# Probabilities of an attention head turned two tiles per DMA transpose, with four slots for their 16-bit halves, in a fused decoder layer

## The diff under test

`prob16` gets four slots, one per tile of a head. One DMA transpose turns two tiles, so that a head needs two issues (after its second and its fourth tile) instead of four; ScalarE's wait before it writes a half is now on the transpose of the same pair one head earlier. The 16-bit rows of the values share a buffer with those of the second layer norm, and the context's rows share one with the normalized rows, which makes the memory for the two new slots; the context is then loaded in slot 0 of its own batch. The context's transposes and products move one step earlier. At the seam of two batches the third layer-norm transpose writes another PSUM bank, so it and the fourth wait for other things than the one before them. VectorE's work on the values is spread over four steps. In the first batch the values' product moves to slot 0, items use the accumulator banks, and the preparation of the feed-forward scales moves from slots 0 to 1 to slot 2.

```diff
     KEY_SPLIT = 10
+    VALUES_AT = {(1, 1): 0, (1, 2): 1, (1, 3): 2, (2, 0): 3}
...
             xwT = [w[:].rearrange("p (a c) d -> p a c d", a=2) for w in pair("xwT", [P, 2 * CC, HD])]
-            ctx_sb = sb("ctx_sb", [P, NT, C])
             ctxT = wd0
...
             kf, vf = hn[:, 0, :], hn[:, 1, :]
+            ctx_sb = hn[:, 2:4, :].rearrange("p a n -> p (a n)").rearrange("p (t c) -> p t c", t=NT)
             xq = pair("xq", [P, S])
             xk = pair("xk", [P, S])
-            l2_rows = sb("l2_rows", [P, 2, 2, S], F16)
             wq_st = sb("wq_st", [P, 2, KC, HD])
...
             prob = sb("prob", [P, 2, S])
-            prob16 = sb("prob16", [P, 2, 2, S], F16)
+            prob16 = sb("prob16", [P, NT, 2, S], F16)
             turned16 = sb("turned16", [P, 2, NT, 2 * NT, P], F16)
...
-            ITEM_AT = {(0, 0): KEY, (1, 0): VALT, (1, 3): CTX, (2, 0): CTX + 1, (2, 1): XQ, (2, 2): XK}
-            EVICT_AT = {(0, 1): KEY, (0, 2): KEY_SPLIT, (1, 1): VALT, (2, 0): CTX, (2, 1): CTX + 1, (2, 2): XQ, (2, 3): XK}
-            ITEM_BANK = [ps_q] * 6 + [ps_pv] * 4 + [ps_q]
-
-            def item_at(b, s, j, last):
+            ITEM_AT = {(0, 0): KEY, (1, 0): VALT, (1, 2): CTX, (1, 3): CTX + 1, (2, 0): XQ, (2, 1): XK}
+            EVICT_AT = {(0, 1): KEY, (0, 2): KEY_SPLIT, (1, 1): VALT, (1, 3): CTX, (2, 0): CTX + 1, (2, 1): XQ, (2, 2): XK}
+            ITEM_BANK = [ps_q, ps_q, ps_pv, ps_q, ps_q, ps_q] + [ps_pv] * 4 + [ps_q]
+
+            def item_bank(n, first):
+                return (acc[0], acc[1], acc[2], acc[3], acc[0], acc[1])[n - KEY] if first and KEY <= n <= XK \
+                    else ITEM_BANK[n]
+
+            def item_at(b, s, j, first, last):
...
                     return None if last else (b + 1, j)
+                if first and s < 2 and j in (0, 3) and (s, j) != (1, 3):
+                    return {(0, 0): (b, KEY), (0, 3): (b, VALT)}.get((s, j))
                 return (b, ITEM_AT[s, j]) if (s, j) in ITEM_AT else None
...
                         sp.wait_ge(xm_mm, START + b * NT)
-                        turned = turned_cross[:, j]
+                        turned = turned_cross[:, j - 1:j + 1]
                     else:
                         sp.wait_ge(pv_mm, prior(b, H, h))
-                        turned = turned16[:, h % 2, j]
-                    sp.dma_start_transpose(turned, prob16[:, j % 2].rearrange("p a n -> p (a n)"))\
-                      .then_inc(p_turned[j], 16)
+                        turned = turned16[:, h % 2, j - 1:j + 1]
+                    sp.dma_start_transpose(turned.rearrange("p t k n -> p (t k) n"),
+                                           prob16[:, j - 1:j + 1].rearrange("p t a n -> p (t a n)"))\
+                      .then_inc(p_turned[j // 2], 16)
...
                         tile = owner(b, s, 2 if j == 0 else 1, H + 1, first)
-                        if tile:
+                        if tile and j % 2 == 0:
                             turn_probabilities(*tile, (j - 1) % NT, last and tile[0] == b)
...
                             load_wo(*owner(b, s, 2, H, first))
-                        if j == 0 and s == 2:
+                        if j == 1 and s == 2:
                             sp.wait_ge(v_split, b + 1)
...
                             sp.dma_start_transpose(v16[:].rearrange("p a c d -> p (a c) d"),
-                                                   v_rows[:].rearrange("p a n -> p (a n)")).then_inc(v_turned, 16)
-                        if j == 2 and s == 4 and not last:
-                            sp.wait_ge(item_mm, START + b * ITEMS + CTX + 2)
-                            sp.dma_start(ctx_sb[:], ctx_dram[b + 1]).then_inc(ctx_loaded, 16)
+                                                   v_rows.rearrange("p a n -> p (a n)")).then_inc(v_turned, 16)
+                        if j == 1 and s == 0:
+                            sp.wait_ge(item_mm, START + b * ITEMS + LN1 + NT)
+                            sp.dma_start(ctx_sb, ctx_dram[b]).then_inc(ctx_loaded, 16)
                         if j == 3 and 4 <= s < 4 + NT and not last:
...
                     elif n == VALT:
-                        pe.wait_ge(q_lo_made, START + b * H + 1)
+                        if not first:
+                            pe.wait_ge(q_lo_made, START + b * H + 1)
                         for c in range(KC):
...
                             pe.wait_ge(at_lo_made, START + b * H)
-                        else:
+                        elif not first:
                             pe.wait_ge(item_lo, split_count(b, n - 1))
...
-                def attend(b, h, half):
+                def attend(b, h, half, last):
                     if half == 0:
-                        for t in range(NT):
+                        for t in range(2):
                             pe.wait_ge(p_turned[t], turn_count(b, h))
                         pe.wait_ge(at_lo_made, START + b * H + h)
+                        if h == H - 2 and not last:
+                            pe.wait_ge(item_lo, split_count(b + 1, 2))
                         if h == 0:
...
                             project(*out_head, j)
-                        if item_at(b, s, j, last):
-                            n = item_at(b, s, j, last)[1]
+                        if item_at(b, s, j, first, last):
+                            n = item_at(b, s, j, first, last)[1]
                             if n == LN1:
                                 pe.wait_ge(q_lo_made, START + b * H + H)
-                            elif n < KEY:
-                                pe.wait_ge(item_lo, split_count(b + 1, n - 1))
-                            item(*item_at(b, s, j, last), ITEM_BANK[n])
+                            elif n == 1:
+                                pe.wait_ge(item_lo, split_count(b + 1, 0))
+                            elif n == 2:
+                                pe.wait_ge(at_lo_made, START + b * H + H - 2)
+                            elif n == 3:
+                                pe.wait_ge(item_lo, split_count(b + 1, 1))
+                            item(*item_at(b, s, j, first, last), item_bank(n, first), first)
                         if j == 2 and not first and CROSS_AT <= s < CROSS_AT + NT:
...
                             cross_product(b - 1, s - CROSS_AT, ps_pv, False)
-                    if s == 2 and first:
-                        for n in range(3):
-                            pe.wait_ge(scales_scaled, n + 1)
-                            for c in range(4):
-                                mm = pe.transpose(acc[n][:, c * P:(c + 1) * P], scale_cols[:, n, c * P:(c + 1) * P],
-                                                  ident[:])
-                            mm.then_inc(scales_mm, 1)
+                        if s == 3 and j == 1 and first:
+                            turn_scales()
...
                 for n in range(NT):
-                    item(0, n, acc[n])
+                    item(0, n, acc[n], True)
                 turn_cross_weights()
...
                     act.wait_ge(rinv_scaled, tiles_before(b, h, j + 1))
-                    if j > 1:
-                        act.wait_ge(p_turned[j - 2], turn_count(b, h))
-                    elif h or not (isinstance(b, int) and b == 0):
-                        act.wait_ge(p_turned[j + 2], turn_count(b, h - 1))
-                    act.activation(prob16[:, j % 2, 0, :], prob[:, j % 2, :], ACT.Copy,
+                    if h or not (isinstance(b, int) and b == 0):
+                        act.wait_ge(p_turned[j // 2], turn_count(b, h - 1))
+                    act.activation(prob16[:, j, 0, :], prob[:, j % 2, :], ACT.Copy,
                                    scale=rinv14[:, h % 2, j:j + 1]).then_inc(p_hi16_made, 1)
...
-                def values_scale(b):
+                def values_part(b, part):
...
                     n = b * 4
-                    dve.wait_ge(item_pre, START + b * 2 + 2)
-                    dve.tensor_reduce(v_max[:], vf, AX.X, ALU.max)
-                    dve.tensor_reduce(v_min[:], vf, AX.X, ALU.min, negate=True).then_inc(v_prepared, 1)
-                    dve.wait_ge(v_prepared, n + 1)
-                    dve.tensor_scalar(v_max[:], v_max[:], v_min[:], SMALLEST, ALU.max, ALU.max).then_inc(v_prepared, 1)
-                    dve.wait_ge(v_prepared, n + 2)
-                    dve.tensor_scalar(v_max[:].bitcast(I32), v_max[:].bitcast(I32), EXPONENT, None, ALU.bitwise_and)\
-                       .then_inc(v_prepared, 1)
-                    dve.wait_ge(v_prepared, n + 3)
-                    dve.tensor_scalar(v_factor[:].bitcast(I32), v_max[:].bitcast(I32), -1.0, 268.0 * ONE,
-                                      ALU.mult, ALU.add)
-                    dve.tensor_scalar(v_back[:].bitcast(I32), v_max[:].bitcast(I32), -28.0 * ONE, None, ALU.add)\
-                       .then_inc(v_prepared, 1)
-
-                def values_split(b):
-
-                    dve.wait_ge(v_prepared, b * 4 + 4)
```

(116 more changed lines are left out.)

## The computation

```python
x = x + attn(layernorm(x))    # 16 heads: softmax(q k^T / sqrt(128)) v, then Wo; k and v shared by the heads
x = x + xattn(layernorm(x))   # key and query from ctx (4, 512, 256); attention (512 x 512) times layernorm(x)
x = x + ffn(layernorm(x))     # 512 -> 4096 -> 512, weights as 4-bit codes with scales, gelu(gate) * up
```

## The kernel as it stood

| | |
|---|---|
| time, median of 3 | 1926.47 us (1924.2 to 1931.36) |
| the profiled execution | 1929.77 us, span 1928.0 us |
| granted TensorE clock, mean | 0.996 |
| PE busy | 1854.2 us (96%) |
| DVE busy | 1227.6 us (64%) |
| ACT busy | 792.7 us (41%) |
| PE busy from 0 to 60 us | 40.27 us |
| PE busy from 110 to 850 us | 366.42 + 330.45 = 696.87 of 740 us |
| PE busy from 940 us to the end | 983.97 of 988.00 us |

### One profiled run, no edit

One profiled execution on the slowest core, in us unless ns is written; L12 is line 12 of the kernel. 1 busy time (PEld: TensorE's weight loads), 2 busy tenths in 40 slices (PEclk: granted clock), 3 DMA queues, 4 the chain that ended last, 5 costly groups with the idle time before them and its releaser, 6 DMA issues.

```text
span 1928.0 us, 25931 instructions
## 1 busy us (share of the span) xinstructions
PE 1854.2 (96%) x8256; PEld 1152.3 (60%) x8256; DVE 1227.6 (64%) x2510; ACT 792.7 (41%) x1499; POOL 329.3 (17%) x310
## 2 busy tenths in 40 slices
PE   5999989999999999988999999999999999999999
PEld 4766666666666666564655555555555555555555
DVE  6767887687867788776755555555555555555543
ACT  4766666565756667563322222222222222222221
POOL 2322122121322123221111111111111111111100
PEclk8999999999999999999999999999999999999999
DMA  6887678565866568872111121112111211121102
GB/s 130 162 151 143 121 144 169 131 128 110 174 133 127 119 137 158 128 127 63 55 42 52 50 62 36 49 49 65 33 51 49 63 37 50 50 59 41 49 19 87
DMA packets 449157, 173.66 MB, mean 90 GB/s; under 512 B 370985, under 2 KB 423977, under 8 KB 449065
## 3 DMA queue, kind: packets, MB, share of 16 engines
q1 hardware_dynamic: 449064, 172.57, 41.6%
HBM read 79.44 MB, written 4.98 MB: 44 GB/s over the span
## 4 chain that ended last, share of the span: by engine, by line
PE 53%; DVE 0%; issue 0%; ACT 0%
PE bank L199 18%; PE bank L201 17%; PE bank L200 17%; PE bank L400 0%; DVE x L1513 0%; DVE act_buf L1498 0%; DVE inter_lo L1506 0%; ACT inter_hi L1451 0%
## 5 line engine op out<-in xcount | busy, mean ns | idle before, releaser
L1441 ACT ACTIVATE act_buf<-bank,row_now 128x512 f32<-128x512 f32 x128 | 87.9, 687 | 477.0 <-PE bank L201 477.0
L1125 DVE SCALAR_TENSOR_TENSOR prob<-prob,rinv 128x512 f16<-128x512 f32 x272 | 224.5, 825 | 75.7 <-ACT prob L976 74.8
L976 ACT ACTIVATE prob<-prob,rinv 128x512 f16<-128x512 f32 x272 | 196.0, 720 | 133.3 <-DMA turned<-prob 82.7
L372 POOL TENSOR_TENSOR dq_w<-dq_turned,scale_cols 128x512 f32<-128x512 f16 x90 | 105.9, 1176 | 827.8 <-DMA dq_turned<-dq_codes 786.5
L966 ACT ACTIVATE prob<-bank,neg_max 128x512 f32<-128x512 f32 x272 | 185.9, 684 | 107.2 <-DVE neg_max L1131 102.3
L199 PE MATMUL bank<-wd_hi,inter_hi 128*128 128x512 f32 x512 | 224.6, 439 | 0.8 <-DVE x L1513 0.8
L1498 DVE SCALAR_TENSOR_TENSOR act_buf<-bank,row_now,act_buf 128x512 f32<-128x512 f32 x128 | 95.9, 750 | 189.7 <-PE bank L201 189.7
L1451 ACT ACTIVATE inter_hi<-act_buf 128x512 fp32r<-128x512 f32 x128 | 80.9, 632 | 303.6 <-DVE act_buf L1498 303.6
L1131 DVE TENSOR_REDUCE neg_max<-bank 128x1 f32<-128x512 f32 x272 | 186.1, 684 | 24.2 <-PE bank L201 22.8
L201 PE MATMUL bank<-wd_hi,inter_lo 128*128 128x512 f32 x512 | 200.3, 391 | 0.0
L200 PE MATMUL bank<-wd_lo,inter_hi 128*128 128x512 f32 x512 | 199.0, 389 | 0.0
(11 more groups left out here) (178 smaller groups left out, 3688.2 us busy)
## 6 DMA issues: line engine op xcount, KB each, us to landing
scale_cols<-scales_T SPq DMA_DIRECT2D x96, 256.0 KB
wq_st<-in_L_attn_Wq_dram SPq DMA_DIRECT2D x64, 256.0 KB, 3.2
wo_st<-in_L_attn_Wo_dram SPq DMA_DIRECT2D x64, 256.0 KB, 3.0
turned<-prob SPq DMA_TRANSPOSE x260, 3.1
x<-in_x_dram SPq DMA_DIRECT2D x16, 256.0 KB, 3.3
packed<-L_ffn_gate_W_packed_dram SPq DMA_DIRECT2D x16, 256.0 KB, 2.9
packed<-n_L_ffn_up_W_packed_dram SPq DMA_DIRECT2D x16, 256.0 KB, 3.0
packed<-L_ffn_down_W_packed_dram SPq DMA_DIRECT2D x16, 256.0 KB, 4.0
```

The costliest lines, as they stand in the source:

```text
L372: ins = pool.tensor_tensor(dq[2][n % 2], dq[1][n % 2], scale_cols[:, n % 3, :], ALU.mult)
L976: act.activation(prob16[:, j % 2, 0, :], prob[:, j % 2, :], ACT.Copy, scale=rinv14[:, h % 2, j:j + 1]).then_inc(p_hi16_made, 1)
L1125: dve.scalar_tensor_tensor(out=prob16[:, j % 2, 1, :], in0=prob[:, j % 2, :], scalar=rinv14[:, h % 2, j:j + 1], in1=prob16[:, j % 2, 0, :] ...
L1441: act.activation(act_buf[n][:], product_banks(g, b, n)[0][:], ACT.Gelu_apprx_tanh, scale=row_now[:, gp, n, 0:1]).then_inc(gelu_made, 1)
```

## Forecast, written ahead of the run

TensorE was taken to set the pace, busy 696.87 of 740 us, so only idle time could be won. Gains of 10, 3, 1 and 2 us made 16 us off 1926.5: 1911 us, between 1898 and 1927 us.

## Timing with the edit

The kernel now needs 1.5% less time.

The kernel with the change takes 1897.38 us (1895.92 to 1898.48) against 1926.66 us before; the ratio is 0.9845 with a 95% interval of 0.9825 to 0.9865, that is 29.3 us or 1.5% less.

A forecast was written before the change was run, and what follows sets the result against it.

The forecast's parts named there:

- half of the 20.1 us of TensorE's named waits: TensorE's waits for exponentials, queries and output weights: half caused by the late ScalarE and gone, 10 us.
- the prediction's ceiling: Where the change acts, only TensorE's 43 idle us from 110 to 850 us and about 20 in the first 60 can be won.
- The seams and the values: Batch seams and context: about 3 us from layer-norm transposes, 1 us from context transposes with VectorE less crowded.
- The 3 us for the layer norm's transposes: At the seams, two of three waits between layer-norm transposes go: about 3 of 5.3 us.
- the 1 us for the context's transposes: Context transposes still wait for one another, 7.3 us, with VectorE less crowded beside them: 1 us gained.
- The first batch: First batch, with the scales' preparation out of its first slots: perhaps 2 us gained.
- Two tiles per transpose: Later issue of a pair's first tile costs nothing: a head's last tile still has almost a whole slot until read.
- the rival of the prediction: TensorE meets late paired transposes at each head: 64 waits of 0.3 us, about 1941 us; slower was given 0.08.

## Afterwards

### Why the prediction missed: right mechanism, terms too small

- **The main cause of the 29.3 us is the four slots.** With the new order kept and one transpose per tile, two slots took 1915.63 us and four 1898.74 us: 16.9 us. In the old order four slots, with the buffers shared that make room for them, took 1910.6 us against 1927.62 us before: 17.0 us. ScalarE's wait for the transposes fell from 68.5 to 1.2 us between 110 and 850 us. With two slots, a tile could not be written until the transpose of two tiles before had read its slot; when such a transpose landed late, the delay went on to ScalarE and from there to TensorE. The longest waits of the first batch, 3.7 and 3.6 us, were for transposes issued on time right behind a store of the scales, which landed after 6.9 and 6.4 us instead of 3.1. When the three stores were issued two slots later, the two heads of 12.96 and 12.83 us went back to 11.0 and the long ones appeared two heads later, so the stores are the cause there. How a store delays the landing is not shown. For the last batch, where heads 8 to 15 lost most, the cause of the late landings was not isolated; four slots removed that loss as well.
- **The step that failed: half of the 20.1 us of TensorE's named waits, 10 us.** The prediction took half of TensorE's waits for exponentials, queries and output weights, between 110 and 850 us, as caused by the late ScalarE. The slots were worth 17 us. Halving was a guess and no row stood behind it. These waits themselves fell by 11 us in the whole change: exponentials and queries from 16.3 to 5.4 us, and output weights hardly at all (3.8 to 3.7), although the prediction counted them in. So what failed was to let these three waits, halved, stand for the whole gain of the slots. Here are two slots and then four, in the new order with one transpose per tile, over the same 3329 matmuls:

```profile
59.38:860.60 801.22, 766.67 (x3329) 523.67 (x3329) 626.97 (x1394) 533.27 (x1073) 200.57 (x166) 1.00 0.72 141
60.00:846.13 786.13, 762.50 (x3329) 524.95 (x3328) 642.72 (x1395) 533.83 (x1073) 203.82 (x166) 1.00 0.74 144
```

  The stretch is 15.1 us shorter, by 10.9 us of idle and 4.2 us of busy time. In the old order it is 18.7 us shorter, by 16.5 and 2.2 us. So the prediction's ceiling, that only idle microseconds can be won, was wrong too. A matmul's record lasts 0.39 us while the next one starts 0.23 us after it, so a wait costs up to 0.16 us more than its idle time (an estimate from these two numbers), and a shorter one shows as none. In the kernel before, an idle of 2.15 us was moreover followed by the clock at half speed for 3.4 us, about 1.6 us more. And waits after 850 us were outside of the prediction's window: head 15 of the last batch took 11.64 us and then 9.58.
- **The seams and the values: forecast 4 us, measured 10 to 11.** The new order of the seam was worth 10.2 us (1908.28 us without any of the new order, 1898.08 with that of the seam alone). The 3 us for the layer norm's transposes were near (their wait fell by 2.4 us). The second failure was the 1 us for the context's transposes, which "still wait for one another": they do, but that wait fell from 7.3 to 1.1 us. Part of its length was VectorE's work on the values, which stood ahead of the context's low part. In the kernel before, VectorE reads so:

```profile
240.81 0.48 DVE L1110 TENSOR_SCALAR v_rows<-hn,v_factor 128x512 f16<-128x512 f32 x1
241.33 0.75 DVE L1112 SCALAR_TENSOR_TENSOR v_rows<-hn,v_factor,v_rows 128x512 f16<-128x512 f32 x1
...
242.29 0.76 DVE L1078 TENSOR_TENSOR wd_lo<-bank,wd_hi 128x256 fp32r<-128x256 f32 x2
```

  and TensorE stood 2.56 us, until 243.10, for that `wd_lo`. Part of it moved on to the context's product (1.9 to 3.9 us). The waits named account for less than the 10.2 us; most of the rest is the clock. From head 1 to the last head the new order of the seam saved 10.0 us, of which 5.8 are idle and 4.2 busy time (in the profiled executions; another 2.4 us lie before head 1, with the start's clock at 0.94 against 1.00). With the old order and four slots the clock was granted at half for about 13.6 us in all around the end of the context's wait at the three seams, with matmuls starting 0.43 us apart instead of 0.23; with the new order it was at full speed there. Whether the earlier items or the spread of the values' work did more was not tried apart.
- **The first batch: forecast 2 us, measured nothing that can be told apart.** With the first batch alone put back the kernel took 1898.08 us against 1897.38 us, with intervals that overlap. Head 1 started 1.1 us earlier with the new order, and the last head did not.
- **Two tiles per transpose: forecast to cost nothing, and it does not.** Back at one tile per transpose the kernel took 1898.74 us. A pair takes 1.91 us to issue against 2 x 1.24, and lands after 4.3 us against 3.1, and the slot of 11 us or so that is left until it is read covers that. TensorE's wait for the transposes, the rival of the prediction, did not appear: it was 0.5 us in one wait before, and is not among its waits of the window after.

### What to carry to other kernels

When an engine waits on a buffer that a DMA frees, and the DMAs of several purposes share one queue, size the ring for the longest landing (here 6.9 us) and not for the usual one (3.1 us). Read when the DMA was issued and when it landed before you blame either: here most were issued on time. Look for the loss where the queue's other traffic is: times from one repetition to the next, read from the trace, show in one column which repetitions pay, where the sums of waits only show that some do. And when an engine waits for a small piece of work, look at what that engine did just before it; spreading that may be worth more than the wait's own chain.

### What was not expected of the hardware

- The transposes issued right behind the first two stores of the scales landed after 6.9 and 6.4 us, against 3.1 us in the median (3.7 us behind the third, which writes another layout), though their own issues took the usual 1.24 us. The plain 256 KB load issued next took 2.56 and 2.43 us to issue, against 0.57 us in the median.
- The issue time of a transpose grows less than its size: 1237 ns in the median for one tile (128 x 1024 of fp16), 1908 ns for two.
- One idle of 2.15 us of TensorE, in a stretch with shorter ones before it, was followed by 3.4 us at 1.2 GHz, and one of 2.36 us, in the old order with four slots, went with 6.8 us of it. One of 2.56 us, at 240 us in the kernel before, left the clock at 2.4 GHz.
